# Retention and mixture-of-experts on eight cores: attention state products in a row, transposes and weight splits at other places

**Profiler page.** One profiled execution on the slowest core, in us unless ns is written; L12 is line 12 of the kernel. 1 busy time (PEld: TensorE's weight loads), 2 busy tenths in 40 slices (PEclk: granted clock), 3 DMA queues, 4 the chain that ended last, 5 costly groups with the idle time before them and its releaser, 6 DMA issues.

```text
span 85.9 us, 2262 instructions; the slowest of 8 cores (84.7 to 85.9 us)
## 1 busy us (share of the span) xinstructions
PE 79.0 (92%) x752; PEld 68.3 (80%) x752; DVE 51.6 (60%) x189; ACT 31.0 (36%) x65; POOL 8.4 (10%) x24
## 2 busy tenths in 40 slices
PE   2999999795999999999999997899999999999970
PEld 2998884472999799889999776788799999899960
DVE  2989737889986695578378520567334622533770
ACT  4332469679020225231122021454745415512200
POOL 0038000000000000000003300223720000000000
PEclk9999999999999999999999999965999999999999
DMA  0959995000000000000000000000000000000011
GB/s 2 290 92 323 298 346 191 0 8 0 4 0 0 8 0 0 0 11 0 0 0 0 8 0 0 0 8 0 0 0 4 0 0 0 8 0 0 0 61 61
DMA packets 2298, 3.69 MB, mean 43 GB/s; under 512 B 240, under 2 KB 880, under 8 KB 2288
## 3 DMA queue, kind: packets, MB, share of 16 engines
q1 hardware_dynamic: 2144, 3.48, 14.1%
q10 hardware_dynamic: 144, 0.09, 0.3%
HBM read 3.30 MB, written 0.26 MB: 41 GB/s over the span
## 4 chain that ended last, share of the span: by engine, by line
PE 82%; DVE 9%; issue 4%; ACT 1%; DVEq 0%; ACTq 0%
PE down L451 14%; PE down L453 14%; PE up L423 8%; PE up L425 7%; PE up L424 7%; PE up L593 6%; PE yy L553 3%; PE yy L549 3%; PE up L439 2%; PE score L537 2%; PE up L445 2%; DVE qmask L889 2%; PE up L451 1%; DVE total L789 1%; PE mix L408 1%
## 5 line engine op out<-in xcount | busy, mean ns | idle before, releaser
L653 ACT ACTIVATE hf<-up 128x512 f32<-128x512 f32 x32 | 18.9, 597 | 34.4 <-PE up L425 31.7
L451 PE MATMUL down<-w2nat,hf 128*128 128x128 f32 x112 | 21.7, 275 | 0.0
L453 PE MATMUL down<-w2nat,hf 128*128 128x128 f32 x112 | 21.7, 275 | 0.0
L451 PEld LDWEIGHTS down<-w2nat,hf 128*128 128x128 f32 x112 | 17.9, 191 | 1.1
L453 PEld LDWEIGHTS down<-w2nat,hf 128*128 128x128 f32 x112 | 17.0, 192 | 0.0
L789 DVE SCALAR_TENSOR_TENSOR total<-down,combine_tok,total 128x128 f32<-128x128 f32 x28 | 8.1, 345 | 11.4 <-PE down L453 11.4
L423 PE MATMUL up<-zhi,w1hi 128*128 128x512 f32 x28 | 14.1, 503 | 0.6 <-DVE w1lo L753 0.6
L425 PE MATMUL up<-zlo,w1hi 128*128 128x512 f32 x28 | 11.6, 413 | 0.0
L424 PE MATMUL up<-zhi,w1lo 128*128 128x512 f32 x28 | 11.5, 410 | 0.0
L789 DVE SCALAR_TENSOR_TENSOR z_more<-down,combine_tok,z_more 128x128 f32<-128x128 f32 x28 | 8.2, 345 | 5.3 <-PE down L453 5.2
L423 PEld LDWEIGHTS up<-zhi,w1hi 128*128 128x128 f32 x28 | 5.6, 200 | 2.8 <-issue 2.4
(11 more groups left out here) (153 smaller groups left out, 116.9 us busy)
## 6 DMA issues: line engine op xcount, KB each, us to landing
w1nat<-w SPq DMA_DIRECT2D x4, 256.0 KB, 6.5
w2nat<-w SPq DMA_DIRECT2D x4, 256.0 KB, 8.0
tl<-tail SPq DMA_DIRECT2D x1, 322.0 KB, 7.4
xin<-x SPq DMA_DIRECT2D x1, 256.0 KB, 2.8
wproj<-w_proj SPq DMA_DIRECT2D x1, 256.0 KB, 6.7
decay_sb<-decay SPq DMA_DIRECT2D x1, 256.0 KB, 8.0
out<-total SPq DMA_DIRECT2D x2, 128.0 KB, 1.7
hd<-head ACTq DMA_DIRECT2D x1, 83.5 KB, 2.7
```

What stands on the lines that cost most here:

```text
L451: pe.matmul(o[:, toks], hf[:, FC * e, toks], w2nat[:, FC * e, :], start=True, stop=False, skip_group_check=True)
L453: return pe.matmul(o[:, toks], hf[:, FC * e + 1, toks], w2nat[:, FC * e + 1, :], start=False, stop=True, skip_group_check=True)
L653: act.activation(hf[:, k, :], up[n % 2][:, :], ACT.Silu).then_inc(s_h, 1)
```

**Timings so far.**

| what | value |
|---|---|
| time, median of 3 runs | 87.7 us (86.94 to 89.09) |
| the profiled execution: its time, its span on the slowest core (5) | 87.43 us, 85.9 us |
| spans of the 8 cores | 84.7 to 85.9 us |
| mean granted TensorE clock | 0.98 on core 5, 1.00 on the others |
| busy: TensorE, weight loads, VectorE, ScalarE, POOL | 92%, 80%, 60%, 36%, 10% |
| chain that ended last, by engine | TensorE 82%, VectorE 9%, issue 4%, ScalarE 1% |
| clear of `k0` on VectorE (L974) | from 3.75 us, 0.70 us; the layernorm's first operation starts at 4.36 us |
| three state-making products in a row (L520, 6 instructions) | 0.61 us of the chain, from 25.05 us |
| VectorE idle before the round's first logits (L795, 12.16 us) | 1.28 us |

**Reference program.**

```python
xn = layernorm(x)                                  # x: (16, 256, 128)
# retention: 16 heads of 8, with decay by distance
attn = einsum('bihd,bjhd->bhij', q, k) * decay / sqrt(8)
y = einsum('bhij,bjhd->bihd', attn, v)             # then a group norm per head, and @ W_o.T
# mixture of experts: twice (LOOPS = 2)
for _ in range(2):
    zn = rmsnorm(z, norm_w)
    combine = combine_weights(zn)                  # 8 experts in 4 groups, router by top-k
    h = silu(einsum('td,efd->tef', zn, w1))        # w1: (8, 256, 128)
    z = z + einsum('ted,te->td', einsum('tef,edf->ted', h, w2), combine)
return x + attention(xn) + ffn(xn)
```

**Modification.** On TensorE, the three state products of an item are made first, in a row, and the narrow ones follow for all four chunks; the transposes of z's second half go ahead of the first up products of round 1 instead of between the halves. The split of w1 moves: group 1 from step 1 to before the first step, group 2 from step 3 to step 6, group 3 from step 5 to step 7 (ScalarE) and step 9 (VectorE). `k0` is cleared by POOL instead of VectorE.

```diff
 ACT_AT = {
-    "w1_high": (None, (0, 1), (0, 3), (0, 5)),
+    "w1_high": (None, None, (0, 6), (0, 7)),
 DVE_AT = {
-    "w1_low": (None, (0, 1), (0, 3), (0, 5)),
+    "w1_low": (None, None, (0, 6), (0, 9)),
@@ TensorE, ret_av
-                for c in range(C):
-                    o = yy[:, b * T + c * Q:b * T + (c + 1) * Q]
-                    if c > 0:
-                        pe.matmul(o, state[:, b, c - 1, :], q1[:, b, (c - 1) * Q:c * Q], start=True, stop=False,
-                                  skip_group_check=True)
+                chunks = [yy[:, b * T + c * Q:b * T + (c + 1) * Q] for c in range(C)]
+                for c in range(1, C):
+                    pe.matmul(chunks[c], state[:, b, c - 1, :], q1[:, b, (c - 1) * Q:c * Q], start=(c == 1),
+                              stop=False, skip_group_check=True)
+                for c, o in enumerate(chunks):
                     for pair in range(QP):
                         for quarter in range(QUARTERS):
                             mm = pe.matmul(o[QROWS * quarter:QROWS * (quarter + 1)],
                                            vpad[:, b, c, quarter, pair].rearrange("p t s d -> p (t s d)"),
-                                           A[:, b, c, quarter, pair * Q:(pair + 1) * Q], start=(c == 0 and pair == 0),
+                                           A[:, b, c, quarter, pair * Q:(pair + 1) * Q], start=False,
...
@@ TensorE, the rounds
                 half_up(r, 0, 0)
                 half_up(r, 1, 0)
-                if r > 0:
-                    norm_transpose(r, 1)
...
                     ret_av(0)
                     norm_transpose(1, 0)
                     ret_av(1)
+                    norm_transpose(1, 1)
@@ ScalarE, before the rounds
                 norm_high(0, n, cols)
+            weights_high(1)
@@ VectorE, ret_k0
-                    dve.wait_ge(s_zero_v, 2)
+                    dve.wait_ge(s_zero_k, 1)
@@ VectorE, before the rounds
-            dve.memset(k0[:].rearrange("p b c n s -> p (b c n s)"), 0.0).then_inc(s_zero_v, 1)
...
             weights_low(0, slice(TB, WG))
+            weights_low(1)
             logits_sum(0)
@@ POOL, its first instruction
+            pool.memset(k0[:].rearrange("p b c n s -> p (b c n s)"), 0.0).then_inc(s_zero_k, 1)
```

More of the change, by code:

```diff
@@ L348, in program @@
         s_zero_v = sem("s_zero_v")
+        s_zero_k = sem("s_zero_k")
         s_spare = sem("s_spare")
```

**Predicted.** TensorE was taken to bound the kernel, with 82% of the chain that ended last. The terms 1.1 + 1.2 + 0.9 + 0.1 = 3.3 us off 87.7 us gave 84.4 us, range 83.3 to 86.0.

**Outcome.** Change in run time: -3.8%.

The changed kernel took 83.96 us (median of 4 runs, 83.79 to 84.16), the kernel before 88.4 us beside it (86.94 to 89.23). The ratio is 0.9616, with a 95% interval of 0.9533 to 0.9698: faster by some 3.8%. The profiled execution took 83.87 us, its span on the slowest core (7) is 82.1 us, and the spans of the eight cores are 81.2 to 82.1 us where they were 84.7 to 85.9 us. The ratio leaves out two of the four runs before (89.09 and 89.23 us), in which the chip was in its slower state, and is not the quotient of the two medians.

A forecast was written before the change was run, and what follows sets the result against it.

The forecast's parts named there:

- fewer changes of array shape on TensorE: Attention products at the turn: three state products in a row at about 0.20 us each, 0.6 us per item, 1.2 in all.
- A shorter VectorE chain to k0: Steps 4 to 6 of round 0: with two w1lo pieces out, k0 and the state products come 1.1 us earlier.
- the first wait: Steps 4 to 6 of round 0: TensorE's 0.61 us wait for group 1's w1lo, counted inside the 1.1 us.
- Transposes ahead of the first up products: At the turn: up products cover TensorE's idle of 0.72 us for zhi and about 0.25 for zlo, 0.9 us.
- the second wait: Second transposes at the turn: TensorE's idle of about 0.25 us for zlo, to be covered, within the 0.9 us.
- The k0 clear: Ahead of the layernorm: 0.70 us moves from VectorE to POOL, but warm-up products end no sooner; at most 0.1 us.
- The way to the other side: Steps 6 to 9 and after the turn: w1's copies delay weighing, a clock drop costs the rest; 88.2 us, slower 0.02.
- The second cost: After the turn: a TensorE clock drop like core 5's costs the rest, on the way to 88.2 us.

**Why the prediction was right.**

The forecast was 84.4 us with a range of 83.3 to 86.0, and the kernel took 83.96 us; the sum had 3.3 us, the spans of the median core show 3.9 us and the ratio of the times stands for 3.4 us. That the total came so near is in part luck: the largest term was 0.56 us too small, the other three together 0.5 us too large, one of them with the wrong sign, and an effect on the clock was in no term.

**Main cause: fewer changes of array shape on TensorE.** The largest part is the order of the attention products. Before, full 128-column state products and groups of 16 narrow 32-column instructions alternated, and each group took 0.36 us, seven groups or 2.54 us per item. With the three state products in a row an item takes 1.74 us, and with the old order put back alone the kernel took 85.41 us, its stages 1.76 us more. When the state products were again put between the narrow ones, but each a chunk ahead so that nothing added to columns just written, the stages took 1.12 us more than the changed kernel's: the cost goes by the number of changes, about 0.14 us each. The Trainium skill, TensorEngine Tiling (Array Packing), section Key Properties, says that a change of tiling mode drains TensorE; the trace agrees as far as it goes: each change cost those 0.14 us, and 64 narrow instructions in a row, which change the tile but not the shape, took 1.03 us without such a step. A drain itself is not to be seen in it.

The prediction had 1.2 us for this. The mechanism was right and the size too small: it counted three changes of shape per item falling to one, where eight fall to two (the entry and the exit of the attention counted), and it took 0.20 us for each state product in a row and little off the narrow groups. Three in a row took 0.71 us (0.24 us each), but the four narrow groups fell from 0.36 to 0.26 us each (1.03 us for the four), because a change costs the group behind it too, whichever shape it has.

**A shorter VectorE chain to k0.** Predicted 1.1 us from taking two pieces of w1lo out of the chain that ends in k0; measured 1.02 us between the first logits sum and the first state-making product, which reads k0. With all the splits back this stage took 9.52 us, with only group 1 early 9.02 us, and in the changed kernel 8.49 us: 0.50 and 0.53 us for a piece. With group 1 alone early TensorE's wait for w1lo was gone, and its wait for k0 was 1.52 us, so the first wait had been inside the second, as the prediction had it.

**Transposes ahead of the first up products.** Predicted 0.9 us; with the old place restored the stage to round 1's first router product took 5.07 us instead of 4.31, so it is worth 0.76 us. The part that missed is the second wait: the 0.72 us for zhi is gone, but the pass that needs zlo still starts after a gap of 0.29 us, because zlo follows zhi on another engine by 0.58 us and the first half's up products cover only the first of them.

This move did a second thing that the prediction had in no term: it kept the clock up. With the second transposes back at their old place alone, 9 of 32 cores over four runs had a mean granted clock of 0.98, as had 29 of 112 in 14 executions of the kernel before; in the changed kernel it was none of 32. The kernel's time is that of its slowest core, and with the old place the cores with the low clock took 0.9 us more than the others (medians of 83.3 and 82.4 us), which the 0.76 us of the stage leaves out. How much of the 3.4 us is owed to this was not separated: the one execution of the 14 in which no core had the low clock took 86.90 us, and the other 13 took 87.48 to 88.40 us.

**The k0 clear.** Predicted at most 0.1 us; with the clear back on VectorE the kernel took 83.47 us and its first logits sum was no later (12.46 us, against 12.54 us). The term had the wrong sign: with the clear on POOL the time is 0.2 us longer than the slowest core's span explains (1.72 to 1.81 us between the two in 24 executions, against 1.50 to 1.59 us in 18 with the clear on VectorE). That is also a part of why the times gained less than the spans. On the cores looked at the start is set by the 30 warm-up products or by the landing of the input, whichever is later. The first stage was 0.30 us shorter in the profile after than in that of before, and this is not the clear's, since it stayed with the clear back on VectorE. It lies within the spread of the cores (12.16 to 13.12 us before), and what varies there was not tried.

**The way to the other side.** The prediction gave 88.2 us for two things that would go wrong. That the pieces of w1's split, now at steps 6 to 9, would delay the weighing of the down products did not happen: 24.84 us from the state-making to the first attention product, against 24.82 us with the pieces at their old steps. VectorE had room there although it looked about 80% busy: TensorE did not wait for it there (busy for all of the 11 us from 22 us on). The second cost, a drop of the clock after the turn, did not come either: none of the changed kernel's four runs has a core below 0.996.

The three terms on TensorE and VectorE are additive: put back singly they lengthen the stages by 1.76 + 1.03 + 0.76 = 3.55 us, and the stages that they touch got 3.54 us shorter (1.02 + 0.07 + 0.80 + 1.65).

**What to carry to other kernels.**

Where full and narrow (tiled) matmuls alternate on a bound TensorE, count the changes of shape and price them from the groups on both sides: here about 0.14 us each, and the reordering itself cost nothing. Where one engine waits twice in a row on another, look at the chain behind the last wait: here only its length counted; take out of that chain whatever is needed later. An engine's busy share in a stretch says little about whether more work fits there; whether the bound engine ever waits for it says more. And a stall on the bound engine can cost more than its own length: count over all cores and runs how often the clock falls behind it.

**What the hardware showed beside this.**

After the turn of the rounds one core of the kernel before ran for some 3.7 us at about half the clock, and one core of the kernel with the second transposes back did the same (each in its profiled execution). TensorE had stood idle for 0.72 us (0.71 us on the second core) some 3 us earlier. The windows view of TensorE; columns: window, its length, TensorE busy (instructions), granted clock, DMA share, GB/s. Core 5 of before:

```profile
53.00:54.00 1.00, 0.28 (x4) 1.00 0.00 0
54.00:56.60 2.60, 2.48 (x17) 1.00 0.00 0
56.60:60.30 3.70, 3.70 (x12) 0.54 0.02 4
60.30:64.00 3.70, 3.70 (x25) 1.00 0.00 0
```

Core 2 of the kernel with the transposes back:

```profile
50.00:51.00 1.00, 0.34 (x4) 1.00 0.00 0
51.00:53.70 2.70, 2.52 (x17) 1.00 0.00 0
53.70:57.40 3.70, 3.70 (x12) 0.54 0.02 4
57.40:60.00 2.60, 2.58 (x18) 1.00 0.00 0
```

At 0.54 the clock is mostly at the lower of its two levels (1.2 instead of 2.4 GHz), and both cores needed 30.8 us from the router product to the end, where the median core took about 29.6 us: 1.2 us. The other seven cores of each had the same idle time and kept their clock (mean at least 0.997), so the idle alone does not decide it.

The idle does bear on how often it happens. Counting the cores with a mean granted clock of 0.98 or less in all executions gives:

| kernel | cores with the low clock |
|---|---|
| before, 14 executions beside the experiments | 29 of 112 |
| changed, second transposes back | 9 of 32 |
| changed, only group 1's split early | 10 of 32 |
| changed | 0 of 32 |
| the other four altered kernels | 0 of 128 |

One edit, the place of the second transposes with its idle of 0.72 us, takes the changed kernel from none to 9; the two kernels with another order of the attention products, run in the same batch, have none of 64. The third row has another idle: TensorE waits 1.52 us for k0 there. In that kernel's profile the clock of core 5 is 0.57 from 22 to 26 us, just behind this wait, the one of core 6 is 0.59 there, and the stage took 26.4 us on both instead of 24.84 us; core 0 fell earlier, behind an idle of 2.07 us for zn. Idle time alone is no measure of it: with all splits back TensorE waits 0.62 and 1.18 us in the same part of the round, and none of 32 cores has the low clock. What tells these apart was not tried.

The warm-up products at the start are uneven: the same 30 took from 5.06 to 6.55 us on the eight cores of the kernel before. On the cores where they took long they, and not the layernorm, set when the transposes began.
